# Three fp32r bias rows in one router pass, and sums that start without a clearing product

## The diff under test

The bias row is split into three fp32r rows (a high part, the high part of the rest, and what is left then) on partitions 0, 32 and 64 of a tile whose other rows are zero. One fp32r pass over 65 rows of ones adds all three, where one fp32 product over one row stood before. VectorE makes these tiles at the start of the kernel. The four clearing products go, with the row of zeros; the first pass of each chunk's first down product has start=True and so overwrites its bank. The waits that stood before a clearing product now stand before that down product.

```diff
+BIAS_ROWS = 65
...
-        zeros = sb("zeros", [1, P], F32R)
+        ones_r = sb("ones_r", [BIAS_ROWS, PW], F32R)
+        rbias = sb("rbias", [BIAS_ROWS, E], F32R)
+        rbias_rest = sb("rbias_rest", [1, E])
+        rbias_low = sb("rbias_low", [1, E], F32R)
...
+                if c == 0:
+                    pe.wait_ge(rbias_step, 7)
-                pe.matmul(b_logits[c][0:PW, 0:TILES * E].rearrange("p (a b) -> p a b", a=TILES), c_(C_ONES, PW, 1), bcast(w(W_RBIAS, E, 1), 1, TILES),
+                pe.matmul(b_logits[c][0:PW, 0:TILES * E].rearrange("p (a b) -> p a b", a=TILES), ones_r[:, :], bcast(rbias[:, :], 1, TILES),
                           start=True, stop=False)
...
-            def down(k, c, hs, slot):
+            def down(k, c, hs, slot, first=False):
                 pe.wait_ge(hidl_ready, k + 1)
                 a = 2 * P
-                for x, y in ((wh, hidh), (wh, hidl), (wl, hidh)):
-                    last = pe.matmul(b_sum[c][:, 0:CW], x[:, hs, a:a + P], y[:, slot, :], start=False, stop=True, skip_group_check=True)
+                for n, (x, y) in enumerate(((wh, hidh), (wh, hidl), (wl, hidh))):
+                    last = pe.matmul(b_sum[c][:, 0:CW], x[:, hs, a:a + P], y[:, slot, :], start=(first and n == 0), stop=True, skip_group_check=True)
                 last.then_inc(down_mm, 1)
...
-                down(k, c, p, k % CH)
-
-            def start_sum(c):
-
-                if c == 0:
-                    pe.wait_ge(zeros_ready, 1)
+                if p == 0:
+                    own_sum(c)
+                down(k, c, p, k % CH, first=(p == 0))
+
+            def own_sum(c):
+
+                if c == 0:
                     pe.wait_ge(gT_ready, 2)
                     pe.wait_ge(rank_ready, 2)
...
-                pe.matmul(b_sum[c][:, 0:CW], zeros[:, :], bandk[0:1, :], start=True, stop=True)
...
             first_gate_up(1)
-            for c in range(3):
-                start_sum(c)
             spread_out(3)
             first_down(0)
...
             first_down(4)
-            start_sum(3)
...
-            dve.tensor_scalar(zeros[:, :], c_(C_ONES, P, 1), 0.0, None, ALU.mult).then_inc(zeros_ready, 1)
+            dve.tensor_copy(ones_r[:, :], c_(C_ONES, PW, BIAS_ROWS)).then_inc(rbias_step, 1)
+            dve.tensor_scalar(rbias[:, :], c_(C_ONES, E, BIAS_ROWS), 0.0, None, ALU.mult).then_inc(rbias_step, 1)
+            dve.wait_ge(rbias_step, 2)
+            dve.tensor_copy(rbias[0:1, :], w(W_RBIAS, E, 1)).then_inc(rbias_step, 1)
+            dve.wait_ge(rbias_step, 3)
+            dve.tensor_tensor(rbias_rest[:, :], w(W_RBIAS, E, 1), rbias[0:1, :].bitcast(F32), ALU.subtract).then_inc(rbias_step, 1)
+            dve.wait_ge(rbias_step, 4)
+            dve.tensor_copy(rbias_low[:, :], rbias_rest[:, :]).then_inc(rbias_step, 1)
+            dve.wait_ge(rbias_step, 5)
+            dve.tensor_copy(rbias[32:33, :], rbias_low[:, :]).then_inc(rbias_step, 1)
+            dve.tensor_tensor(rbias[64:65, :], rbias_rest[:, :], rbias_low[:, :].bitcast(F32), ALU.subtract).then_inc(rbias_step, 1)
```

More of the change, by code:

```diff
@@ L172, in build @@
         bq1_ready, qbias_ready, band_ready = sem("bq1_ready"), sem("qbias_ready"), sem("band_ready")
-        pads_ready, zeros_ready = sem("pads_ready"), sem("zeros_ready")
+        pads_ready, rbias_step = sem("pads_ready"), sem("rbias_step")
         x0_mm, x0_ready = sem("x0_mm"), sem("x0_ready")
```

## The program it belongs to

```
router_logits = einsum('bsd,ed->bse', x, router_w) + bias        # 64 experts
shared_out    = einsum('bsef,edf->bsd', silu(hg) * hu, shared_w_down) / 2
router_probs  = softmax(router_logits)
topk_p, topk_i = top_k(router_probs, 6);  topk_p /= sum(topk_p) + 1e-9
# each expert takes at most C tokens, in the order of the tokens
expert_out    = einsum('ecf,edf->ecd', silu(hg) * hu, w_down)
out           = shared_out + sum over the chosen experts of gate * expert_out
h             = h + out
```

## Baseline

| what | us |
|---|---|
| median of three runs | 353.59 |
| lowest and highest run | 351.84, 354.37 |
| the profiled execution's own time | 351.31 |
| its span in the profile | 349.4 |
| TensorE busy | 332.1 (95%) |
| GpSimd busy | 258.0 (74%) |
| VectorE busy | 227.0 (65%) |
| ScalarE busy | 209.8 (60%) |
| TensorE's share of the chain that ended last | 78% of the span |

### One profiled run, no edit

How to read it: one execution, slowest core, us unless ns; L and a number is a source line. 1 busy time by engine, 2 the same in 40 slices (tenths; PEclk the granted TensorE clock), 3 DMA queues, 4 the chain that set the end, 5 groups by cost and what they waited for, 6 DMA issues and landing times.

```text
span 349.4 us, 7135 instructions
## 1 busy us (share of the span) xinstructions
PE 332.1 (95%) x1955; PEld 283.0 (81%) x1955; DVE 227.0 (65%) x467; ACT 209.8 (60%) x490; POOL 258.0 (74%) x271
## 2 busy tenths in 40 slices
PE   3999998899999999999999999999999999999994
PEld 2553446677687888899999999999999999999992
DVE  0223898667876577766766766766766766766665
ACT  1116886767566455576676666666666666766762
POOL 1000355875846557899999999999999999999992
PEclk9999999999989589999999999999999999999998
DMA  8940000000020202996576566567566567556102
GB/s 294 383 122 2 0 1 1 24 24 3 0 60 2 58 23 47 239 237 166 122 165 168 122 172 163 119 170 163 124 169 164 124 153 178 127 159 173 34 0 94
DMA packets 15280, 39.77 MB, mean 114 GB/s; under 512 B 2072, under 2 KB 11040, under 8 KB 15264
## 3 DMA queue, kind: packets, MB, share of 16 engines
q1 hardware_dynamic: 15264, 39.58, 42.8%
HBM read 38.36 MB, written 1.20 MB: 113 GB/s over the span
## 4 chain that ended last, share of the span: by engine, by line
PE 78%; DVE 8%; ACT 4%; issue 3%; DMA 3%; POOL 2%; SPq 1%; POOLq 0%; DVEq 0%; ACTq 0%
PE bank L572 20%; PE bank L563 14%; PE bank L565 13%; PE bank L564 13%; PE bank L355 4%; DMA pat<-patches 3%; PE bank L434 2%; PE bank L473 1%; PE bank L518 1%; PE bank L454 1%; PE bank L534 1%; PE bank L425 1%; PE bank L443 1%; POOL hid L1234 1%; DVE ssum L1003 1%
## 5 line engine op out<-in xcount | busy, mean ns | idle before, releaser
L1234 POOL TENSOR_TENSOR hid<-prod,pat 128x392 f32<-128x392 f32 x128 | 144.4, 1148 | 13.9 <-DVE prod L1076 11.7
L1082 DVE TENSOR_TENSOR hidl<-hid,hidh 128x392 fp32r<-128x392 f32 x132 | 85.6, 649 | 66.5 <-PE bank L572 33.4
L854 ACT ACTIVATE hidh<-hid 128x392 fp32r<-128x392 f32 x132 | 69.8, 529 | 69.3 <-POOL hid L1234 69.1
L563 PE MATMUL bank<-x2h,wh 128*128 128x392 f32 x264 | 94.1, 356 | 0.0
L565 PE MATMUL bank<-x2h,wl 128*128 128x392 f32 x264 | 90.9, 344 | 0.0
L564 PE MATMUL bank<-x2l,wh 128*128 128x392 f32 x264 | 90.7, 344 | 0.0
L1076 DVE TENSOR_TENSOR prod<-bank,act_g 128x392 f32<-128x392 f32 x132 | 73.9, 561 | 2.9 <-ACT act_g L848 2.7
L848 ACT ACTIVATE act_g<-bank 128x392 f32<-128x392 f32 x132 | 64.4, 489 | 7.3 <-PE bank L565 6.0
L563 PEld LDWEIGHTS bank<-x2h,wh 128*128 128x128 f32 x264 | 50.1, 190 | 4.7 <-issue 0.7
L564 PEld LDWEIGHTS bank<-x2l,wh 128*128 128x128 f32 x264 | 50.4, 191 | 0.0
L565 PEld LDWEIGHTS bank<-x2h,wl 128*128 128x128 f32 x264 | 50.2, 190 | 0.0
(11 more groups left out here) (142 smaller groups left out, 415.4 us busy)
## 6 DMA issues: line engine op xcount, KB each, us to landing
pat<-gate_scratch SPq DMA_DIRECT2D x60, 392.0 KB, 5.2
wraw<-experts SPq DMA_DIRECT2D x33, 192.0 KB, 2.4
pat<-patches SPq DMA_DIRECT2D x3, 1176.0 KB, 12.2
pat<-patches SPq DMA_DIRECT2D x2, 588.0 KB, 4.9
pat<-gate_scratch SPq DMA_DIRECT2D x12, 98.0 KB, 2.7
out<-xman SPq DMA_DIRECT2D x4, 196.0 KB, 2.1
wts<-weights SPq DMA_DIRECT2D x1, 691.0 KB, 6.7
cst<-consts SPq DMA_DIRECT2D x1, 520.5 KB, 7.0
```

What stands on the lines that cost most here:

```text
L563: pe.matmul(b[:, 0:CW], wh[:, hs, a:a + P], x2h[:, c, :], start=True, stop=False)
L854: act.activation(hidh[:, slot, :], hid[:, s, :], ACT.Copy).then_inc(hidh_ready, 1)
L1082: dve.tensor_tensor(hidl[:, slot, :], hid[:, s, :], hidh[:, slot, :].bitcast(F32), ALU.subtract).then_inc(hidl_ready, 1)
L1234: pool.tensor_tensor(hid[:, s, :], prod[:, s, :], gate, ALU.mult).then_inc(hid_ready, 1)
```

## Expected

TensorE was taken as the limit for about fifteen microseconds where the change acts; 2.0 us on its chain plus 0.3 us mostly off it gave 2.3 us, from 353.6 to 351.3 us, 8 times in 10 between 348.2 and 353.8 us.

## Timing with the edit

The kernel needs nearly the same time, 0.5% more.

| | before | after |
|---|---|---|
| executions in the comparison | 22 | 22 |
| median | 350.91 us | 350.86 us |
| lowest, highest | 347.28, 360.70 us | 348.10, 358.49 us |
| ratio to before (95% interval) | | 1.005 (1.0025 to 1.0074) |
| profiled execution, its span | 351.31, 349.4 us | 350.31, 348.3 us |

Where 2.3 us faster had been forecast, the ratio says 0.5% slower, and the medians say no change. The ratio leaves out the executions over 1.5% above the fastest of their kernel (10 of 22 before, 5 of 22 after), while the medians cover all.

A forecast was written before the change was run, and what follows sets the result against it.

The forecast's parts named there:

- 2.0 us of the removed work lay on the path: TensorE's chain of waits, 103 to 125 us: third bias 0.45, fourth 0.8, three clearing products 0.73 us given back.
- The term of the third bias: Third bias, a 0.60 us piece of TensorE's chain between 103 and 125 us: claimed to give back 0.45 us.
- The price of a pass: One fp32r pass on TensorE: at most 0.24 us for 392 columns, estimated 0.15 us for 256 columns.
- the fall of the clock begins behind one-row passes: TensorE at clock 0.55, 114 to 125.4 us, costing about 5 us: may come shorter or elsewhere without one-row work.
- The way to a slower kernel that was named: Clock fall starting earlier, or a second in the stretch after: 4 to 5 us, end 355.5 us; over 1% slower, chance 0.07.
- VectorE's preparation would be absorbed: Six VectorE operations before 11 us delay the first product's reader by some 0.6 us; the next reader, 4.9 us later, absorbs it.
- The later reader that was to absorb the delay: VectorE's next reader at the kernel's start, 4.9 us later after a transfer, claimed to absorb some 0.6 us.
- an earlier start of the loop is passed on: From 140 us TensorE is busy 199.7 of 200 us, so little of an earlier start is lost.
- the last clearing product is worth little: Fourth clearing product at 136.4 us, mostly off the chain: counted with the first two biases at 0.3 us together.
- The baseline of 353.6 us: Whole kernel before the change: the starting time from which 2.3 us was subtracted to reach 351.3 us.

## Looking back

### Why the prediction was wrong

The change removed TensorE passes that stood ahead of waits, and it was forecast to take 2.3 us off, 353.6 to 351.3 us. It made the kernel 0.5% slower by the ratio (1.005, 1.0025 to 1.0074), while the medians over all executions, 350.91 and 350.86 us, show neither gain nor loss. That 350.86 us lies so near the forecast 351.3 us is luck: the starting point was 2.7 us too high, and the gain did not come.

**The main cause.** Most of the passes that went away ran while ScalarE's table load and VectorE's small operations of softmax and router held the path. TensorE now waits in their place and falls to half clock more often. The unchanged kernel, in 59 executions beside later experiments, ran at a mean granted clock of 0.992 or more in 31; the changed one in none of 22, with 0.989 the highest. In the trace of the kernel after, the clock is 0.79 between 100 and 104 us and 0.57 between 126 and 130 us, where a second trace of the unchanged kernel (349.1 us) has 1.00. There TensorE's part takes 1.4 and 1.6 us longer. With these idle times filled by 21 more products that nobody reads, and everything else as after the change, 9 of 12 executions were at 0.992 or more, and the ratio to the kernel before went from 1.005 to 0.9973 (0.9945 to 1.0001), 2.7 us less. The falls follow idle times of 1.98 us, and of 0.91 and 0.41 us close together. The kernel before already held such filling products in the stretch of the second fall, 5, 7 and 3 of them; the change made the idle time there larger than they covered.

The clock gate is described in the Trainium skill, "TensorE: Matmul & The Clock Gate", section "What's actually happening": a gate sets the array's clock by how busy it has been of late, and half rate is the default state. The trace agrees, with 0.34 us per product ahead of the idle time and 0.53 us behind it. The section "A second HAM failure mode: psum-queue depth-cycling" of that page tells of another kernel, where frequent micro-idles between groups of products make the clock swing. A fall behind waits of 0.91 and 0.41 us fits that.

**Step by step.**

- That 2.0 us of the removed work lay on the path (the third bias 0.45 us, the fourth 0.8 us, three clearing products 0.73 us): this is the step that failed, for the fourth bias and the clearing products. They were read from the chain of waits of one execution whose clock was 0.55 from 114 to 125.4 us, where TensorE held that stretch. In a trace of the same kernel at full clock, the chain there ran through ScalarE and VectorE. From the last product of squares to the product that spreads the gates it took 11.03 us, and 10.98 us after the change: 0.05 us in place of 1.5 us. The 1.2 us that TensorE had less to do became idle time, 0.48 us before and 1.64 us after. The term of the third bias was right: that bias is on the chain at full clock too, went from 0.60 to 0.12 us, and the stretch around it, from the last output projection to the last product of squares, from 4.33 to 3.83 us. So about 0.5 us of the 2.0 us was won, and the two falls of the clock took 3.0 us.
- The price of a pass: right. The estimate was 0.15 us for 256 columns in fp32r; 0.12 us was measured on the chain of waits, against 0.60 us in fp32.
- That the fall of the clock begins behind one-row passes, so that it may shrink when they go, which widened the range downwards: wrong in sign. With that work gone the falls became more frequent. The way to a slower kernel that was named, a fall that comes earlier or a second one, is what happened, at 3.0 us in two places, partly given back. It had been put at 4 to 5 us with an end at 355.5 us and a low chance.
- That VectorE's preparation would be absorbed: wrong. It took 1.49 us, and TensorE waited 0.86 us for VectorE's reading of the first product, where it had not waited before; the second chunk's patch product stands behind that wait in TensorE's order, and started at 14.41 us. In two traces of the unchanged kernel it started at 13.38 and 14.81 us, so the cost is smaller than the scatter of the start. The later reader that was to absorb the delay does not help, since the wait is TensorE's and not VectorE's. And it is not the main cause: the kernel before with the preparation alone gave 1.0033 (0.9992 to 1.0075), which does not tell 1.0 us from nothing, and moving it behind the first product in the kernel after brought no gain (1.0124), the time being lost again at half clock.
- That an earlier start of the loop is passed on, and that the last clearing product is worth little: the start did not come earlier. At 93 us the traced execution of the kernel after was 0.4 us ahead of the full-clock trace of the kernel before; it lost 1.4 us in the first fall, won 0.5 us with the third bias, and lost 1.6 us in the second fall, so that the next gates' product was 2.0 us later (133.77 against 131.81 us). The end was 1.0 us later (348.3 against 347.3 us). About 1.0 us came back in between: the fourth clearing product took 0.37 us, and TensorE's idle time in the loop, 0.76 us of 200 us before and none after, covers the rest.
- The baseline of 353.6 us came from three executions that were slower than most (the one traced, at 351.31 us, had a mean clock of 0.977). In the 22 of the comparison the median was 350.91 us.

**What stays open.** The share of each part is not settled. The preparation alone gave 5 of 12 at 0.992 or more, the clearing products gone alone 8 of 14, both with the long fp32 bias 3 of 12 with a ratio of 1.004 (1.000 to 1.008), and the short bias with the preparation but with the clearing products kept none of 6, at 1.0144 (1.0075 to 1.0212). Five bias passes in place of one gave the bias its time back (0.65 to 0.73 us against 0.60 us) and brought the high clock back once in 8; one of the two falls was gone in its trace, behind 1.84 us of idle time, the other, behind 0.67 us and then 0.40 us, was not. Nor does idle time ahead explain every fall: in the first trace of the kernel before, the clock was 1.00 up to 115 us and then fell, behind 0.43 us of idle time in the 15 us ahead. Filling the idle time was tried on the kernel after alone. The kernel before also had executions with a fall, so it might gain from it too, and part of the 2.7 us may be no undoing of the change. At a clock of 0.992 or more, the filled kernel took 347.61 us in the median and the kernel before beside it 348.52 us; my estimate from these two is that the change is worth about 0.9 us where the clock holds, not 2.3 us.

### What to carry to other kernels

When a trace shows TensorE at half clock, its chain of waits overstates what TensorE's work is worth; take a second trace at full clock before pricing a saving from it. Removing work from an engine that is about to wait saved nothing here, and on TensorE it cost clock: look at the idle time ahead of each wait before and after, and if it grows, fill it with products that nobody reads. Where executions of one kernel scatter, list the granted clock of each of them: here that separated the kernels (0 of 22 against 31 of 59, in different groups) more plainly than the times did.

### What was not expected of the hardware

The clock fell behind waits of 1.98 us, and of 0.91 and 0.41 us close together. A few tenths of a microsecond may decide it, though no run varied the wait alone: the idle time ahead of one product was 1.68 us in a trace of the kernel before and 1.84 us in the kernel with five bias passes, with no fall behind it, and 1.98 us and 1.97 us in two kernels where the clock fell. The same program fell or did not fall from one execution to the next, with times of 347.1 to 362.4 us. A stretch paced by VectorE took 8.48 us in the kernel before at full clock; with the preparation added and TensorE at a clock of 0.69 between 95 and 100 us it took 8.47 us (92.88 to 101.35 us), so this fall cost nothing, since TensorE had idle time to lose.
